# Later beta products on GpSimd, and a split value projection around the late transposes, at the start of an attention and FFN kernel

### What does this kernel compute?

```python
xn = _layernorm(x, axis=-1)                       # x: (8, 512, 512), float32
# _L0_attn_ref(xn, ...)
Xn = _layernorm(X, gamma, beta)
QKV = Xn @ W_in + b_in                            # 512 -> 3 * 512
Q, K, V = jnp.split(QKV, 3, axis=-1)
K = _rotary(K, ROT_DIM)
V = _rotary(V, ROT_DIM)
A = jnp.sum(_cos_sim(K) * _cos_sim(V), axis=-2)
A = (1.0 - IDENTITY_WEIGHT) * A + IDENTITY_WEIGHT
Y = (A[:, None, :] * Q) @ W_out + b_out + X
# _L0_ffn_ref(xn, ...), 512 -> 2048 -> 512
hidden = relu(einsum('bsd,hd->bsh', xn, sign(up_weight)) * up_scale)
out = einsum('bsh,dh->bsd', hidden, sign(down_weight)) * down_scale * output_scale
x = x + Y + out
```

### What does the change do?

GpSimd waits for all eight low pieces before its three beta additions. TensorE computes the first two of the four feature steps of tile 1's values (six matmuls), then the late transposes, then the other six matmuls, then `beta_value`. VectorE adds the value bias (`set_bias(1)`) only after the low parts of tiles 2 and 3, ahead of the biased values of tile 0.

```diff
@@ GpSimd
+            pool.wait_ge(piece_lo, 2 * K)
             for n in range(1, K):
                 add_beta_v(n)
@@ VectorE
+            def set_bias(j):
+                dve.wait_ge(*((beta_mm, K), (beta_v_mm, 1))[j])
+                nc.vector.tensor_tensor(bias_kv[:, j, :], banks[6 + j][:], bias_kv[:, j, :],
+                                        ALU.add).then_inc(bias_kv_set, 1)
+                dve.wait_ge(bias_kv_set, j + 1)
...
                             biased(base, b, 0, (0,))
                             transposed_lo(2, banks[4])
+                            transposed_lo(3, banks[5])
+                            set_bias(1)
                             biased(base, b, 0, (1,))
-                            transposed_lo(3, banks[5])
...
-            for j in range(2):
-                dve.wait_ge(*((beta_mm, K), (beta_v_mm, 1))[j])
-                nc.vector.tensor_tensor(bias_kv[:, j, :], banks[6 + j][:], bias_kv[:, j, :], ALU.add).then_inc(bias_kv_set, 1)
-            dve.wait_ge(bias_kv_set, 2)
+            set_bias(0)
             dve.wait_ge(piece_lo, 2 * K)
@@ TensorE
-            def keys_values(b, r, j):
+            def keys_values(b, r, j, part=range(K)):
...
-                for k in range(K):
+                for k in part:
...
-                last.then_inc(kv_mm, 1)
+                if part[-1] == K - 1:
+                    last.then_inc(kv_mm, 1)
...
                     if first:
+                        keys_values(b, 1, 1, range(2))
+                        late_transposes()
+                        keys_values(b, 1, 1, range(2, K))
                         beta_value()
-                        late_transposes()
-                    keys_values(b, 1, 1)
+                    else:
+                        keys_values(b, 1, 1)
```

### Where does the old version spend its time?

The page is one execution under the profiler, slowest core; times in us unless marked ns, Lnnn a source line. Parts: engine busy times, 40 slices in busy tenths (PEclk is TensorE's granted clock), DMA queues, the critical chain, the costliest instruction groups (busy, mean ns, idle before and its releaser), DMA issues.

```text
span 825.4 us, 11505 instructions
## 1 busy us (share of the span) xinstructions
PE 818.3 (99%) x3630; PEld 674.4 (82%) x3630; DVE 572.8 (69%) x1067; ACT 320.5 (39%) x601; POOL 145.3 (18%) x162
## 2 busy tenths in 40 slices
PE   8999999999999999999999999999999999999998
PEld 6788888888888888888888888888888888888886
DVE  7965776689685685957859578695686856776423
ACT  5575333543443333433424335143341432424332
POOL 2468003002030020400203002130021201121000
PEclk9999999999999999999999999999999999999999
DMA  8377517463136632265223662346512555114511
GB/s 283 103 268 264 208 56 289 122 220 105 52 116 193 176 104 96 98 190 174 78 102 116 189 168 61 102 140 191 168 48 89 185 170 165 51 64 130 145 32 52
DMA packets 62716, 114.78 MB, mean 139 GB/s; under 512 B 7904, under 2 KB 8032, under 8 KB 62688
## 3 DMA queue, kind: packets, MB, share of 16 engines
q1 hardware_dynamic: 62688, 114.43, 43.8%
HBM read 97.60 MB, written 16.81 MB: 139 GB/s over the span
## 4 chain that ended last, share of the span: by engine, by line
PE 97%; DVE 2%; DMA 0%; SPq 0%; ACT 0%; issue 0%
PE bank L1350 14%; PE bank L1351 14%; PE bank L1364 14%; PE bank L1365 14%; PE bank L1233 8%; PE bank L1232 8%; PE bank L1231 8%; PE bank L1288 5%; PE bank L1290 5%; PE bank L1289 5%; PE bank L1372 1%; DVE win_lo L899 1%; PE bank L1245 0%; DMA res<-in_w_in 0%; PE bank L1238 0%; DVE zt_lo L892 0%
## 5 line engine op out<-in xcount | busy, mean ns | idle before, releaser
L1350 PE MATMUL bank<-zt_hi,up_ring 128*128 128x512 f32 x480 | 187.7, 391 | 0.0
L1351 PE MATMUL bank<-zt_lo,up_ring 128*128 128x512 f32 x480 | 186.9, 389 | 0.0
L1042 DVE TENSOR_TENSOR hid_lo<-full,hid_hi 128x512 fp32r<-128x512 f32 x128 | 94.4, 742 | 124.8 <-ACT hid_hi L713 124.5
L712 ACT ACTIVATE full<-bank,uscale_c 128x512 f32<-128x512 f32 x128 | 88.1, 688 | 230.5 <-PE bank L1351 230.1
L1364 PE MATMUL bank<-down_ring,hid_hi 128*128 128x512 f32 x416 | 161.9, 389 | 0.0
L1365 PE MATMUL bank<-down_ring,hid_lo 128*128 128x512 f32 x416 | 161.9, 389 | 0.0
L1351 PEld LDWEIGHTS bank<-zt_lo,up_ring 128*128 128x128 f32 x480 | 90.1, 188 | 18.5
L1350 PEld LDWEIGHTS bank<-zt_hi,up_ring 128*128 128x128 f32 x480 | 90.1, 188 | 18.5
L699 ACT ACTIVATE junk<-kvb 128x512 bf16<-128x512 f32 x64 | 40.4, 631 | 164.0 <-DVE kvb L922 134.7
L1364 PEld LDWEIGHTS bank<-down_ring,hid_hi 128*128 128x128 f32 x416 | 78.1, 188 | 17.0 <-DVE hid_lo L1042 0.8
L1365 PEld LDWEIGHTS bank<-down_ring,hid_lo 128*128 128x128 f32 x416 | 78.1, 188 | 16.0
(11 more groups left out here) (190 smaller groups left out, 1441.5 us busy)
## 6 DMA issues: line engine op xcount, KB each, us to landing
up_ring<-up_store SPq DMA_DIRECT2D x108, 256.0 KB, 2.6
down_ring<-down_store SPq DMA_DIRECT2D x96, 256.0 KB, 2.6
res<-in_x SPq DMA_DIRECT2D x8, 1024.0 KB, 5.4
out<-res SPq DMA_DIRECT2D x32, 256.0 KB, 2.0
xz<-in_x_cols SPq DMA_DIRECT2D x6, 1024.0 KB, 5.5
xz<-in_up SPq DMA_DIRECT2D x16, 256.0 KB, 3.9
xz<-in_down SPq DMA_DIRECT2D x14, 256.0 KB, 4.4
kvb<-in_x SPq DMA_DIRECT2D x14, 256.0 KB, 3.5
```

Source lines behind the costliest of these rows:

```text
L712: nc.scalar.activation(full[:, c % FULL_SLOTS, :], bank[:], ACT.Relu, scale=uscale_c[:, c:c + 1])
L1042: nc.vector.tensor_tensor(hid_lo[:, c % HID_SLOTS, :], full[:, c % FULL_SLOTS, :], hid_hi[:, c % HID_SLOTS, :].bitcast(F32), ALU.subtract) ...
L1350: mm(bank[:], sign[:, k, :], zt_hi[:, k, :], start=(k == 0), stop=False)
L1351: last = mm(bank[:], sign[:, k, :], zt_lo[:, k, :], start=False, stop=(k == K - 1))
```

### How long did it take before?

| | |
|---|---|
| median of 3 runs | 825.36 us (825.29 to 825.45) |
| the profiled execution's own time | 827.16 us |
| its span | 825.4 us |
| PE busy | 818.3 us (99%) |
| DVE busy | 572.8 us (69%) |
| ACT busy | 320.5 us (39%) |
| POOL busy | 145.3 us (18%) |
| start of one projection matmul to the next, 25 to 38 us | 0.23 us |

### Faster or slower?

Change in run time: +0.16%.

The changed kernel takes 826.54 us (median of 20 runs) against 825.36 before, 1.18 us more. The ratio is 1.0016, with a 95% interval of 1.0009 to 1.0023: slower by some 0.16%, and the interval just reaches past 0.2%. The event they are counted from is A, the start of the last weight piece but one on VectorE (the row that writes from `acc_p`): 16.10 us before, 16.22 after.

A forecast was written before the change was run, and what follows sets the result against it. The prediction took TensorE to bound the kernel, with VectorE's chain from tile 0's biased values to hidden chunk 1 ending last. Those values starting 1.1 us later gave a sum of +1.0 us: 826.3 us, range 824.7 to 827.2.

The forecast's parts named there:

- TensorE's gain is not kept: TensorE begins tile 2 some 0.25 us earlier (0.2 - 1.36 + 0.9), but VectorE's chain to hidden chunk 1 ends last.
- The biased values start 1.1 us later: Tile 0's biased values on VectorE wait for beta matmuls and bias addition, starting 1.1 us later; chunk 1's low part follows.
- VectorE works nearly without a break behind them: From tile 0's biased values at 27.11 us VectorE works nearly continuously to hidden chunk 1's low part, awaited at 47.62.
- The normalisation 0.2 us later: VectorE's normalisation of tiles 2 and 3 comes 0.2 us later, GpSimd's three additions holding the small operations before it.
- the other side: GpSimd's additions leave gaps for the statistics: normalisation 1.5 us earlier, biased values 0.4 earlier, 824.9 us; chance of faster 0.06.
- The sum: Whole kernel: +1.0 us in all, giving 826.3 us; within 0.2% given chance 0.80, slower 0.14.

### Why was the prediction right?

**The main cause.** The loss of 1.18 us (825.36 to 826.54 us) comes from what VectorE now does ahead of the biased values of tile 0. They start 4.71 us after the normalisation of tile 2 instead of 3.64, and from there it is 19.8 us, in the kernel before as in the changed one, to VectorE's low part of the second hidden chunk (chunk 1), which TensorE waits for. Of the 1.07 us, 0.72 are VectorE's new order and 0.35 the wait for the beta matmuls, which TensorE now computes behind the late transposes. With VectorE's new order alone, on the old kernel, the time was 826.21 us; with the old order put back, and the beta matmuls ahead of the transposes as that order needs, it was 825.41, although GpSimd's wait and the split projection stayed. With the late order kept and only the first two hidden chunks pulled ahead on VectorE, it was 825.59.

**TensorE's gain is not kept: right.** The prediction had TensorE begin tile 2 about 0.25 us earlier and lose that to the low part of chunk 1. In the traces TensorE's last matmul ahead of the second layer starts at 43.42 instead of 43.86 us, 0.44 earlier, or 0.56 counted from the last weight piece but one on VectorE (which starts at 16.10 us before and 16.22 after). So the gain was larger than predicted, because the normalisation did not come later (below). Then TensorE waits 1.20 us for the low part of chunk 0, and its weight loads 0.28 us for that of chunk 1 (0.17 before). With the beta matmuls moved ahead of the transposes, the wait ahead of the transposes fell from 1.27 to 0.43 us, the one ahead of the second layer rose from 1.20 to 1.34, and the time fell by 0.47 us to 826.07; counted from that piece to the end of the traces it fell by 0.29, about what the biased values came earlier (0.33).

The Trainium skill, "Perfetto Trace Analysis", section "Optimization Strategy", advises finding the gaps on the engine that limits the kernel and letting what they wait for start sooner or finish faster. The gap here was real, 1.72 us on an engine busy for 99% of the span. The trace adds that a gap that is only filled, while the chain behind the next dependency isn't shortened, comes back at that dependency.

**The biased values start 1.1 us later: about right, but partly by luck.** Counted from the same weight piece they start 0.99 us later. The prediction's 1.1 held 0.2 for a later normalisation, which leaves 0.9 behind it; measured were -0.08 and 1.07, and the two errors nearly cancel. It also put the 0.9 to the beta matmuls and the bias addition that follows them, and that is the smaller share. With VectorE's new order alone, where the beta matmuls were long done, the values started 0.72 us later in relation to the normalisation; the wait for the beta matmuls made the other 0.35. The 0.72 is VectorE's own work, which the prediction doesn't name: in the old order the low part of tile 3 came behind the biased values and is now ahead of them (starts 0.6 us apart), and the value bias, added back to back with the key bias before, is now followed by its own landing.

**VectorE works nearly without a break behind them: right in the length, not in the picture.** The prediction counted the stretch from the biased values to chunk 1 as VectorE's own work. But VectorE waits in it for GpSimd's products of tile 0, 0.56 us before and 0.97 after. That wait is why the stretch did not get shorter when the low part of tile 3 left it.

**The normalisation 0.2 us later: off, but small.** Counted from the same piece it came 0.08 us earlier (7.29 instead of 7.37 us). The mechanism was as described: the last piece gained 1.04 us (1.78 to 0.74) and GpSimd's additions then held two operations of the statistics, 1.26 and 1.15 us, instead of one. So the other side that the prediction named, 824.9 us by a normalisation 1.5 us earlier, did not come. GpSimd's wait alone left the time at 825.33 us.

**The sum.** Predicted +1.0 (from values 1.1 us later; the prediction doesn't say where the 0.1 went), measured +1.18 us with an interval of about 0.75 to 1.9. From that piece to the end of the span the two traces differ by 1.1 us. The difference of 0.2 to the prediction is smaller than these measurements can settle.

### What carries over to other kernels?

Before filling a gap on the engine that limits the kernel, follow the chain of the other engines to the next place where that engine waits or nearly waits; if that chain has no slack, only its start counts. Moving small operations ahead of the chain's first one costs their full length there, even when no engine is waited for; behind it they may lie in a wait that is there anyway, as the low part of tile 3 did here. In a long serial stretch, take what the limiting engine waits for as soon as its inputs are there, and the sums that nobody needs yet behind it; here that alone gave 0.95 us back.

### What did the runs show of the hardware that was not expected?

GpSimd's additions cost VectorE nearly the same in both places. Before, they held the last piece (1.78 against 0.74 us) and one two-element addition (1.26 against 0.15), 2.15 us together; after, two operations that take 0.17 us undisturbed took 1.26 and 1.15, 2.07 us together. The holds of the small operations ended with the addition: held from 20.75 to 21.90 us, the addition ran from 20.57 to 21.86. GpSimd was held as well: before, its first two additions took 1.60 and 1.56 us beside the pieces, after the change 1.29 each. The statistics of the rows ran beside an addition unhindered, and the small addition that had been held now falls between two of GpSimd's:

```profile
17.55 1.27 DVE L835 BATCH_NORM_STATS2 bn<-xz 128x6 f32<-128x512 f32 x2
...
19.01 0.15 DVE L847 TENSOR_TENSOR st<-bn 128x2 f32<-128x2 f32 x1
```

(Changed kernel, VectorE's timeline; GpSimd's first addition ran from 17.71 to 19.00, the second from 19.14.) The two statistics took 1.27 us, as much as in the kernel before.

The Trainium skill, "SBUF — State Buffer", section "SBUF: two separate sides", says that VectorE and GpSimd share a pair of ports as an exclusive lock for the whole instruction, and that on VectorE's side it is wanted by operations with two inputs in SBUF (against a GpSimd operation that reads SBUF, as these additions do) and by those in a mode that uses both ports. The traces agree for the last piece and the small addition, which have two such inputs and were held (1.78 and 1.26 us), and for the statistics, which have one and were not (1.27 us). The two operations held after the change have one such input and a constant; by the Trainium skill's section they would have to run in the mode with both ports, and no run here shows by itself that they do.
